# One load per half of the q and k weights, a pause of the loads behind x, and new orders of work in a two-block cross-attention kernel

### What is the reference?

```python
# block 0 (C=256, T=112 rows of tgt=x, J=375 rows of src=ctx, H=16 heads of 16, F=1024)
h1 = layernorm(tgt, ln1_g, ln1_b)
q, k, v = heads(split(h1 @ sa_wqkv, 3))
wei = softmax(masked(einsum('bhtd,bhsd->bhts', q, k) * C**-0.5, causal, padding))
result = tgt + merge(wei @ v) @ sa_wproj + sa_bproj
xq, xs = layernorm(result, ln2_g, ln2_b), layernorm(src, ln2_g, ln2_b)
k2, v2 = heads(split(xs @ ed_wkv, 2)); q2 = heads(xq @ ed_wq)
wei2 = softmax(einsum('bhtd,bhjd->bhtj', q2, k2) * C**-0.5)
result = result + merge(wei2 @ v2) @ ed_wproj + ed_bproj
result = result + relu(layernorm(tgt, ln3_g, ln3_b) @ ff_w1 + ff_b1) @ ff_w2 + ff_b2
# block 1 (one head of 256): x = result, y = ctx, mask [T, J]
q1, k1, v1 = x @ Wq.T + bq, y @ Wk.T + bk, y @ Wv.T + bv
out = softmax(where(mask == 0, -1e9, q1 @ k1.T)) @ v1 + x
```

### Which lines change?

The weights of q and k become one tensor `wqk` in two halves, one for each half of the output channels, each loaded by one 256 KB transfer. The order of loads is new: x, the two halves of `wqk`, then `wkT` and `yT` (one transfer each instead of two), y, `wv`, `w1`, and the mask last. SyncE waits until x has landed before it issues the third load and all later ones. TensorE computes k1 behind the self-attention scores, has two more warm-up matmuls, and all four lists and the bank table are new.

```diff
-WARM = (4, 3)
+WARM = (4, 3, 2)
...
 PE_ORDER = """
-    warm.0 warm.1 cT pad_s k1.0.0 k1.1.0 x_T.0 x_T.1 k1.1.1 k1.0.1 q.0 k.0 q.1 k.1 sa_s.0 sa_s.1 sa_s.2
-    sa_s.3 rows_s up.1 up.2 up.5 v up.3 up.4 sa_t.0 sa_t.1 sa_t.3 up.0 sa_t.2 sa_rT.0 sa_rT.1 sa_v.0 sa_v.1
-    sa_v.2 sa_v.3 y_T.0 proj.0 proj.1 y_T.1 up.6 k2.1.0 k2.0.0 k2.1.1 r_T.0 r_T.1 k2.0.1 q2.0 q2.1 up.7 x_s.0
-    v2.0 v2.2 x_t.0.0 v2.1 x_t.0.1 x_s.2 x_t.0.2 dn.0 dn.1 x_t.2.0 dn.2 x_s.1 x_t.0.3 x_t.2.1 x_t.2.2 dn.3
-    x_t.2.3 x_t.1.1 x_t.1.3 res_T x_s.3 x_v.2 x_v.0 x_t.1.2 x_t.1.0 x_t.3.3 x_t.3.1 s1_o x_rT.0 x_t.3.0
-    x_t.3.2 x_rT.1 x_v.1 x_v.3 proj2.0 proj2.1 v1.0 q1.0 q1.1 s1.0 s1.1 v1.1 v1.2 pT.0 pT.1 r2 out.0 out.1""".split()
+    warm.0 warm.1 cT warm.2 x_T.1 x_T.0 pad_s rows_s k.0 q.0 q.1 k.1 sa_s.0 sa_s.1 sa_s.2 sa_s.3 k1.0.0
+    k1.1.0 k1.0.1 k1.1.1 v sa_t.0 sa_t.1 up.6 sa_rT.0 up.3 sa_t.2 sa_t.3 up.1 sa_v.0 sa_v.1 sa_v.2 sa_v.3
+    sa_rT.1 proj.0 up.5 proj.1 y_T.0 y_T.1 up.2 up.7 up.4 up.0 k2.0.0 r_T.0 r_T.1 k2.0.1 q2.0 v1.0 x_s.0 q2.1
+    k2.1.0 k2.1.1 v2.2 x_t.0.1 x_t.0.2 x_s.2 x_t.0.0 dn.0 x_t.0.3 v2.1 dn.1 x_s.1 x_t.2.3 x_t.2.0 dn.2 dn.3
+    v2.0 x_s.3 x_v.0 x_t.1.1 x_t.2.1 x_t.1.0 x_t.1.2 x_rT.0 x_t.2.2 x_t.3.1 x_t.1.3 x_t.3.0 res_T x_t.3.2
+    x_t.3.3 x_rT.1 x_v.2 x_v.1 x_v.3 proj2.0 proj2.1 s1_o q1.0 q1.1 s1.0 s1.1 v1.2 v1.1 pT.0 r2 pT.1 out.0
+    out.1""".split()
 
 ACT_ORDER = """
-    sa_m.0 sa_m.1 sa_m.3 x1T.0 x3T.0 k1_e.0 q_e.0 k_e.0 k_e.1 sa_x.1 sa_x.0 sa_x.3 sa_x.2 sa_te.1 sa_te.3
-    sa_te.2 sa_rTe.0 up_e.5 up_e.3 sa_rTe.1 xsT.0 xsT.1 up_e.0 xqT.0 k2_e.1 k2_e.0 q2_e.0 x_x.0.0 x_x.0.3
-    x_x.0.1 x_x.0.2 v2_e.2 v2_e.0 v2_e.1 x_te.0.1 x_x.2.3 x_x.2.0 x_x.2.1 x_x.2.2 x_te.0.2 x_te.0.3 x_x.1.1
-    x_x.1.3 x_x.1.0 x_x.1.2 x_te.2.1 x_te.1.3 x_x.3.3 x_x.3.1 x_x.3.0 x_x.3.2 x_te.3.1 x_te.3.0 x_te.3.2
-    x_rTe.0 x_rTe.1 v1_e.0 q1_e.0 s1_x.0 v1_e.1 s1_x.1 v1_e.2 pT_e.1""".split()
+    chan x1T.0 x3T.0 rows_e sa_m.1 q_e.0 sa_x.0 sa_x.1 sa_x.2 sa_x.3 sa_te.1 sa_te.2 sa_te.3 sa_rTe.1 up_e.5
+    up_e.6 xsT.1 xsT.0 up_e.3 up_e.0 xqT.0 k2_e.0 v1_e.0 x_x.0.3 x_x.0.2 x_x.0.1 x_x.0.0 x_te.0.2 x_x.2.0
+    x_x.2.3 x_x.2.2 x_x.2.1 x_x.1.0 x_x.1.2 x_x.1.1 x_x.1.3 v2_e.0 x_x.3.0 x_x.3.1 x_te.1.0 x_x.3.2 x_te.1.2
+    x_x.3.3 x_te.2.2 x_te.3.0 x_te.1.3 pre2 q1_e.0 s1_x.0 s1_x.1 v1_e.1 pT_e.1 v1_e.2""".split()
 
 DVE_ORDER = """
-    x_st pad_b x_ag x_ep hide chan x_hat sa_m.2 x1T.1 k1_e.1 y_st q_e.1 y_ag x3T.1 y_ep sa_mx.1 sa_mx.3
-    sa_mx.0 up_e.1 sa_u.3 rows_e sa_mx.2 v_e sa_rx.0 sa_sm.3 up_e.4 sa_te.0 y_b sa_rx.1 y_hat.2 y_hat.0
-    y_hat.1 sa_ae.0 sa_ae.1 res r_st r_ag r_ep r_hat xqT.1 up_e.6 up_e.2 q2_e.1 x_mx.0.0 x_mx.0.3 up_e.7
-    x_mx.0.1 x_mx.0.2 x_te.0.0 x_mx.2.3 x_mx.2.0 x_mx.2.1 x_mx.2.2 x_te.2.0 x_mx.1.1 x_mx.1.3 x_mx.1.0
-    x_te.2.2 x_mx.1.2 res2 x_te.1.1 x_te.2.3 x_rx.0 pre2 x_mx.3.3 x_mx.3.1 x_mx.3.0 x_mx.3.2 x_te.1.2
-    x_te.1.0 x_te.3.3 x_rx.1 s1_f x_ae.0 x_ae.1 x2T q1_e.1 s1_mx pT_e.0 r2b l1_r fin""".split()
+    x_st x_ag x_ep x_hat pad_b x1T.1 hide x3T.1 sa_m.0 sa_m.2 sa_m.3 k_e.0 q_e.1 k_e.1 y_st sa_mx.0 sa_mx.2
+    sa_mx.1 sa_mx.3 sa_u.3 y_ag k1_e.1 y_ep v_e sa_rx.0 k1_e.0 sa_rTe.0 y_b sa_te.0 y_hat.0 sa_sm.3 sa_rx.1
+    up_e.1 sa_ae.0 y_hat.2 sa_ae.1 y_hat.1 res r_st r_ag r_ep up_e.4 r_hat up_e.7 up_e.2 xqT.1 q2_e.0
+    x_mx.0.3 x_mx.0.2 x_mx.0.1 x_mx.0.0 k2_e.1 q2_e.1 v2_e.2 x_mx.2.0 x_mx.2.3 x_mx.2.2 x_mx.2.1 v2_e.1
+    x_te.0.3 x_te.0.0 x_mx.1.0 x_mx.1.2 x_mx.1.1 x_te.2.0 x_mx.1.3 x_te.0.1 x_te.2.3 res2 x_rx.0 x_mx.3.0
+    x_mx.3.1 x_te.1.1 x_mx.3.2 x_rTe.0 x_mx.3.3 x_te.2.1 x_te.3.1 x_rx.1 x_te.3.2 x_rTe.1 x_te.3.3 x_ae.0
+    x_ae.1 x2T s1_f q1_e.1 s1_mx pT_e.0 r2b l1_r fin""".split()
 
 POOL_ORDER = """
-    x_rs y_rs xb r_rs""".split()
+    x_rs xb y_rs r_rs""".split()
 
 LOADS = """
-    x wkT.0 yT.0 yT.1 wkT.1 wk wq y w1 wv wproj wqT wq2 wproj2 wkv2 mask wvT w2""".split()
+    x wqk.1 wqk.0 wkT yT y wv w1 wkv2 wproj wproj2 wq2 w2 wvT wqT mask""".split()
 
 BANKS = [t.split() for t in (
-    "sa_s.0 sa_t.0 sa_t.2 sa_o.1 y_T.1 k2.0 x_s.0.0 x_t.0.0 x_s.2.0 x_t.2.0 x_s.1.0 x_s.3.0 x_rT.0",
-    "sa_s.1 sa_t.3 sa_o.0 x_s.0.1 x_s.2.1 x_s.1.1 x_s.3.1 x_t.3.1",
-    "sa_s.2 sa_rT.0 y_T.0 up.6 x_s.0.2 x_s.2.2 x_s.1.2 x_s.3.2 x_t.3.2 v1.2",
-    "sa_s.3 up.3 q2.0 x_s.0.3 x_s.2.3 x_s.1.3 x_t.1.1 x_s.3.3 x_t.3.3 x_rT.1",
-    "warm.1 k1.0 q.1 up.1 v sa_t.1 sa_rT.1 proj k2.1 up.7 x_t.0.1 dn res_T x_t.1.0 x_t.3.0 q1.1 v1.1 "
-    "pT.0 out",
-    "cT x_T.0 q.0 k.1 up.5 r_T.1 q2.1 v2.0 x_t.2.1 x_t.1.2 s1 pT.1",
-    "pad_s k1.1 k.0 up.2 v2.1 x_t.0.2 x_t.0.3 x_t.2.3 x_o.0 proj2 q1.0 r2",
-    "x_T.1 rows_s up.4 up.0 r_T.0 v2.2 x_t.2.2 x_t.1.3 x_o.1 v1.0",
+    "sa_s.0 v up.3 x_s.0.0 x_s.2.0 v2.1 x_s.1.0 x_s.3.0 x_t.1.2 res_T",
+    "sa_s.1 sa_t.2 sa_o.0 proj up.7 x_s.0.1 x_s.2.1 x_s.1.1 x_s.3.1 x_t.2.2 x_rT.1 q1.0",
+    "sa_s.2 y_T.0 k2.0 x_s.0.2 x_s.2.2 x_s.1.2 x_s.3.2 x_t.3.0 v1.1",
+    "sa_s.3 sa_t.0 sa_rT.1 q2.0 x_s.0.3 x_s.2.3 x_s.1.3 x_s.3.3 x_o.1 s1 r2",
+    "warm.1 rows_s k.1 k1.0 sa_t.3 sa_o.1 up.4 r_T.1 q2.1 dn x_t.2.1 x_t.3.2 pT.1",
+    "cT pad_s q.0 k1.1 up.6 up.2 v2.2 x_t.0.3 x_t.2.3 x_t.1.0 x_t.3.1 x_t.3.3 pT.0 out",
+    "warm.2 x_T.1 k.0 sa_rT.0 up.1 up.5 y_T.1 x_t.0.1 x_o.0 proj2 q1.1 v1.2",
+    "x_T.0 q.1 sa_t.1 up.0 r_T.0 v1.0 k2.1 x_t.0.2 x_t.0.0 x_t.2.0 v2.0 x_t.1.1 x_rT.0 x_t.1.3",
 )]
...
+        wqk = sb("wqk_sb", [P, CC, 2, CC, P])
...
             for s in LOADS:
+                if s == LOADS[2]:
+                    sp.wait_ge(loaded["x"], 16)
                 if s == "x":
                     load("x", x_in[:, :], x)
                 if s == "y":
                     y_rows = y_in[:, :, :].rearrange("p n c -> p (n c)")
                     load("y", y_rows[0:HEAVY, :], y_d[0:HEAVY, :])
                     load("y", y_rows[HEAVY:JC, :], y_d[HEAVY:JC, :])
-                if s in ("yT.0", "yT.1"):
+                if s == "yT":
+                    load("yT", yT[:, :, :].rearrange("p c n -> p (c n)"), yT_d)
+                if s in ("wqk.0", "wqk.1"):
                     n = int(s[-1])
-                    load(s, yT[:, n, :], yT_d[:, J * n:J * n + J])
-                if s in ("wkT.0", "wkT.1"):
-                    n = int(s[-1])
-                    load(s, wkT[:, n, :], wkT_d[:, C * n:C * n + C])
+                    load(s, wqk[:, n, :, :, :].rearrange("p w c n -> p (w c n)"), wqk_d[:, 2 * C * n:2 * C * n + 2 * C])
...
                 if kind in ("q", "k"):
                     once.wait_ge(x1T_set[0], 1)
                     once.wait_ge(x1T_set[1], 1)
-                    once.wait_ge(loaded["w" + kind], 16)
-                    t = opened(s)
-                    project(t[:, 0:T], wq if kind == "q" else wk, P * n, x1T).then_inc(filled[where[s]], 1)
+                    once.wait_ge(loaded[f"wqk.{n}"], 16)
+                    t = opened(s)
+                    project(t[:, 0:T], wqk[:, n, "qk".index(kind), :, :], 0, x1T).then_inc(filled[where[s]], 1)
...
-                    once.wait_ge(loaded[f"yT.{c}"], 16)
-                    once.wait_ge(loaded[f"wkT.{c}"], 16)
+                    once.wait_ge(loaded["yT"], 16)
+                    once.wait_ge(loaded["wkT"], 16)
...
-        "wq": by_chunk(wqkv[:, 0:C]),
-        "wk": by_chunk(wqkv[:, C:2 * C]),
+        "wqk": np.ascontiguousarray(wqkv[:, 0:2 * C].reshape(CC, P, 2, CC, P).transpose(1, 3, 2, 0, 4).reshape(P, -1)),
```

More of the change, by code:

```diff
@@ L131, in build_program @@
     yT_d = given("yT", [P, CC * J])
-    wkT_d = given("wkT", [P, CC * C])
+    wqk_d = given("wqk", [P, CC * 2 * C])
     pad = given("pad", [1, T], mybir.dt.from_np(np.dtype(bool)))
@@ L137, in build_program @@
     weights = {n: given(n, [P, w]) for n, w in (
-        ("wq", CC * C), ("wk", CC * C), ("wv", CC * C), ("wkv2", CC * 2 * C), ("wproj", CC * C), ("wq2", CC * C),
-        ("wqT", CC * C), ("wvT", CC * C), ("w1", CC * F), ("w2", FC * C), ("wproj2", CC * C))}
+        ("wv", CC * C), ("wkv2", CC * 2 * C), ("wproj", CC * C), ("wq2", CC * C),
+        ("wkT", CC * C), ("wqT", CC * C), ("wvT", CC * C), ("w1", CC * F), ("w2", FC * C), ("wproj2", CC * C))}
     out = nc.dram_tensor("out", [T, C], F32, kind="ExternalOutput").ap()
@@ L162, in build_program @@
         brow = sb("brow", [T, 2, C])
-        wq, wk, wv, wproj, wq2, wkT, wqT, wvT, wproj2 = (sb(n + "_sb", [P, CC, C]) for n in (
-            "wq", "wk", "wv", "wproj", "wq2", "wkT", "wqT", "wvT", "wproj2"))
+        wqk = sb("wqk_sb", [P, CC, 2, CC, P])
+        wv, wproj, wq2, wkT, wqT, wvT, wproj2 = (sb(n + "_sb", [P, CC, C]) for n in (
+            "wv", "wproj", "wq2", "wkT", "wqT", "wvT", "wproj2"))
         wkv2 = sb("wkv2_sb", [P, CC, 2 * C])
@@ L167, in build_program @@
         w2 = sb("w2_sb", [P, FC, C])
-        held = {"wq": wq, "wk": wk, "wv": wv, "wkv2": wkv2, "wproj": wproj, "wq2": wq2, "wqT": wqT, "wvT": wvT,
+        held = {"wv": wv, "wkv2": wkv2, "wproj": wproj, "wq2": wq2, "wkT": wkT, "wqT": wqT, "wvT": wvT,
                 "w1": w1, "w2": w2, "wproj2": wproj2}
@@ L248, in build_program @@
```

(5 more changed lines are left out.)

### What did one profiled run look like?

One profiled execution on the slowest core, in us unless ns is written; L12 is line 12 of the kernel. 1 busy time (PEld: TensorE's weight loads), 2 busy tenths in 40 slices (PEclk: granted clock), 3 DMA queues, 4 the chain that ended last, 5 costly groups with the idle time before them and its releaser, 6 DMA issues.

```text
span 61.2 us, 1204 instructions; the slowest of 8 cores (59.4 to 61.2 us)
## 1 busy us (share of the span) xinstructions
PE 53.7 (88%) x435; PEld 39.1 (64%) x435; DVE 35.7 (58%) x94; ACT 31.5 (51%) x106; POOL 4.4 (7%) x17
## 2 busy tenths in 40 slices
PE   2993979848999989999999999999999799999920
PEld 0321629643989868857688587598686589777600
DVE  3458150589586995545388096299999832230530
ACT  0636455105968555617349859199269800409100
POOL 5421000005040000030000000000000000000000
PEclk9999999998559999999999999999999999999999
DMA  0789999989999991000000000000000000000002
GB/s 0 181 50 287 315 260 260 310 230 300 348 313 321 369 364 59 5 0 0 0 0 11 0 0 0 0 0 0 0 0 0 11 0 0 0 0 0 0 0 75
DMA packets 2749, 6.23 MB, mean 102 GB/s; under 512 B 334, under 2 KB 1210, under 8 KB 2488
## 3 DMA queue, kind: packets, MB, share of 16 engines
q1 hardware_dynamic: 2698, 6.15, 34.0%
q10 hardware_dynamic: 46, 0.02, 0.2%
HBM read 6.05 MB, written 0.11 MB: 101 GB/s over the span
## 4 chain that ended last, share of the span: by engine, by line
PE 51%; DMA 16%; DVE 15%; SPq 7%; ACT 4%; issue 3%; DVEq 0%
DMA w_sb<-w 16%; PE psum L752 9%; PE psum L891 9%; SPq L282 7%; PE psum L905 4%; PE psum L867 4%; PE psum L920 4%; ACT x_p L455 4%; PE psum L927 3%; DVE x_over L687 3%; DVE sa_over L619 3%; DVE x_neg L672 3%; PE psum L989 3%; PE psum L970 2%; PE psum L939 2%
## 5 line engine op out<-in xcount | busy, mean ns | idle before, releaser
L455 ACT ACTIVATE x_p<-psum,x_neg 112x375 f32<-112x375 f32 x16 | 9.0, 574 | 4.2 <-DVE x_neg L672 4.2
L672 DVE TENSOR_REDUCE x_neg<-psum 112x1 f32<-112x375 f32 x16 | 7.8, 538 | 3.5 <-PE psum L920 3.5
L927 PEld LDWEIGHTS psum<-identf,x_p 112*125 112x125 f32 x48 | 6.3, 188 | 2.0 <-issue 0.7
L927 PE MATMUL psum<-identf,x_p 112*125 112x112 f32 x48 | 7.3, 284 | 0.0
L752 PEld LDWEIGHTS psum<-x3T,w_sb 128*128 128x128 f32 x32 | 5.3, 243 | 1.4 <-DMA w_sb<-w 1.1
L752 PE MATMUL psum<-x3T,w_sb 128*128 128x112 f32 x32 | 5.8, 336 | 0.3 <-DMA w_sb<-w 0.2
L403 ACT ACTIVATE sa_p<-psum,sa_neg 112x112 f32<-112x112 f32 x12 | 4.1, 360 | 3.3 <-DVE sa_neg L598 3.3
L460 ACT COPY x_pT<-psum 125x336 f32<-125x336 f32 x8 | 3.4, 455 | 1.6 <-PE psum L927 1.6
L677 DVE COPY x_pT<-psum 125x336 f32<-125x336 f32 x8 | 3.8, 500 | 0.8 <-PE psum L927 0.6
L905 PE MATMUL psum<-w_sb,hT 128*112 128x256 f32 x16 | 4.0, 379 | 0.0
L875 PE MATMUL psum<-yT_sb,wkT_sb 128*128 128x375 f32 x8 | 3.0, 500 | 1.0 <-DMA yT_sb<-yT 1.0
(11 more groups left out here) (145 smaller groups left out, 96.2 us busy)
## 6 DMA issues: line engine op xcount, KB each, us to landing
w_sb<-w SPq DMA_DIRECT2D x2, 1024.0 KB, 11.6
wq_sb<-wq SPq DMA_DIRECT2D x2, 256.0 KB, 7.6
wproj_sb<-wproj SPq DMA_DIRECT2D x2, 256.0 KB, 10.2
wkv_sb<-wkv SPq DMA_DIRECT2D x1, 512.0 KB, 11.9
yT_sb<-yT SPq DMA_DIRECT2D x2, 187.5 KB, 4.4
y_in<-y SPq DMA_DIRECT2D x1, 336.0 KB
wkT_sb<-wkT SPq DMA_DIRECT2D x2, 128.0 KB, 3.4
wk_sb<-wk SPq DMA_DIRECT2D x1, 256.0 KB, 4.9
```

Of the source, the lines that this page charges most:

```text
L455: act.activation(x_p[:, n, p, :], psum[0:T, where[t], 0:J], ACT.Exp, bias=x_neg[:, n, p:p + 1], accum_out=x_sum[:, n // 2, h:h + 1]).then_ ...
L672: dve.tensor_reduce(x_neg[:, n, p:p + 1], take(f"x_s.{n}.{p}")[0:T, 0:J], AX.X, ALU.max, negate=True)\
L927: last = tr(t[0:JC, T * j:T * j + T], x_p[:, n, p, JC * j:JC * j + JC], identf[0:T, 0:T])
```

### What were the times without the change?

| | us |
|---|---|
| time, median of 3 runs | 63.07 (62.47 to 63.65) |
| time of the profiled execution | 63.05 |
| its span, slowest core (all: 59.4 to 61.2) | 61.2 |
| TensorE matmul busy | 53.7 (88%) |
| VectorE / ScalarE / GpSimd busy | 35.7 / 31.5 / 4.4 |
| k1 matmuls (L875, 8 of 128x375) busy | 3.0 |
| k2 matmuls (L867, 8 of 128x375) busy | 2.9 |
| loads: bytes read | 6.05 MB |

### What was predicted before the run?

TensorE was taken as full from about 15 to 48 us, so only an earlier start of that stretch counts. Sum: 63.1 - 1.2 (earlier start) - 0.3 (half of k2) = 61.6 us, range 60.3 to 63.3 us.

### What happened to the run time?

The edit cost 1.1% of the run time.

The changed kernel takes 63.40 us (median of 20 runs, 62.59 to 64.08), the kernel before 62.81 us (median of 20 runs on the same occasions). The ratio is 1.0113, with a 95% interval from 1.0077 to 1.0149: slower by 1.1%. The profiled execution took 63.44 us; its slowest core has a span of 61.7 us, the others 59.8 to 61.2 us.

What follows compares the result with a forecast made beforehand.

Steps and rivals of the forecast that it cites:

- q and k start near 7 us, 2.3 us earlier: Front: with their weights right behind x, q and k start near 7 us instead of 9.30, some 2.3 us earlier.
- Its rival: Loads: pause behind x empties queues about 1 us; y, wv, w1 land 1 to 2 us later; 63.6 us, no own chance.
- The scores are complete near 10.7 us: Self-attention: VectorE evicts q and k ahead of y's statistics, so scores complete near 10.7 us instead of 13.7.
- y's statistics hold the first exponential at 13.1 us, 1.3 us earlier: Softmax start: y lands near 11.4 us again, statistics precede the first maximum; exponential at 13.1 us, 1.3 us earlier, not 3.
- TensorE computes k1 (3.0 us) in the shadow of the softmax, and what stands behind it is done 1.2 us earlier: Behind the scores: k1 runs to about 13.7 us, then v; work behind it at 14.9 us done about 1.2 us earlier.
- the idle times of the first 15 us: Front: no engine is full in the first 15 us; self-attention stands on loads and on steps that block their engine.
- Half of k2 taken out from ahead of the cross-attention gives 0.3 us: Ahead of the first cross-attention scores: half of k2 removed where VectorE is full, perhaps another 0.3 us.
- the forecast of about even: Tail of the kernel: about even, with no gain or loss counted in the sum.

Runs made afterwards that it cites:

- old front, new back: Kernel before with its loads and steps up to the self-attention scores kept, the changed kernel's orders and bank table behind them: 65.33 us, ratio 1.0264.

### Why was the prediction wrong?

Forecast was 61.6 us, 2.4% faster; measured is 1.1% slower, 63.40 us against 62.81.

**The main cause of the slowdown is SyncE's wait for x ahead of the third load.** That load is the second half of the q and k weights, which TensorE takes first (k.0 and q.0). It can be issued only when x has landed, at 3.24 us, and it lands at 8.27 us on the slowest core, where TensorE stands 1.72 us for it. Without the wait the same kernel takes 62.93 us, 0.8% faster than before (ratio 0.9924, 0.9880 to 0.9969); with the wait one load later, so that only this half is freed, 62.80 us, ratio 1.0012 (0.9976 to 1.0047). In both the slowest core's last write is 0.8 us earlier than with the wait (58.62 and 58.59 us for 59.43). The ratios differ by more than that, 1.9% and 1.0%, since the kernel before took 63.38 us on the chip of the first and 62.82 on that of the second. The wait brought little in return: x was there at 3.24 us on the slowest core, for 3.26 before, and 0.1 us earlier in the mean over the cores (3.1 us for 3.2, both against the kernel before and without the wait). The Trainium skill, page DMA: Bandwidth & Descriptors, section Anatomy of one DMA, SWDGE (gpsimd) path, says of transfers issued through GpSimd that a semaphore wait happens on the issuing sequencer ahead of dispatch, and that the transfer engines themselves only work off their queues; these loads are issued by SyncE, and there the trace agrees, as both halves are issued in 0.89 us with the wait behind them and in 2.42 us with it between them.

**Why the early start gave no 2% even without the wait: TensorE's work only changed places, and the part that now leads runs slowly.** That the wait is a cause is shown by taking it out; this second part is read from the traces, and no run isolates it. Five steps of the prediction, in order:

1. *q and k start near 7 us, 2.3 us earlier.* They started at 6.5 to 8.6 us, on the slowest core at 8.51 for 9.30 before. The prediction did name the pause, but as a delay of y, wv and w1; it overlooked that the third load is half of the very weights it had arriving early. Without the wait they start at 7.1 to 8.1 us. Its rival (the pause delays y, wv and w1, 63.6 us) came near the measured 63.40 us, but by loads other than the one that TensorE stood for.
2. *The scores are complete near 10.7 us.* Two cores of the profiled execution had them even earlier (9.7 us); four had their scores at 13.1 to 14.0 us, two at 11.6 and 12.3. There q and k took up to 3.75 us and the scores 1.85, for 2.04 and 1.22 on a fast core, up to 2.3 us more on the way to the softmax. On the slowest core the granted clock is 0.66 and 0.54 of full speed in the windows from 6 to 12 and 12 to 15 us, that is largely at 1.2 GHz. On another core matmuls just as long stand in a window recorded at 1.00. The slow cores are of two kinds. On the slowest the two matmuls just ahead of the 1.72 us of waiting took 1.06 us, as on a fast core, and q and k behind it 3.73: all four cores that stood for the late half of the weights had slow matmuls behind that wait, so the pause is read as costing more than the idle time. On two cores that did not stand for it, those two matmuls already took 2.00 us; without the pause, or with it one load later, there are five and three such cores. The Trainium skill, page TensorE: Matmul & The Clock Gate, Part 1, Seeing it yourself, warns that the recorded clock events are not fully reliable and are to be checked against a second measure; here the matmul durations (3.75 us for 16) had to do that. The kernel before had a slow stretch too: on seven of its eight cores the first four k1 matmuls took 2.87 us, for 1.53 on the eighth. It hit k1 and not q, k and the scores, which took 2.0 to 2.2 and 1.2 to 1.3 us. That moving k1 away brought the slow stretch onto q and k is how the traces read, but the warm-up matmuls and the order ahead of q and k changed with it and no run parts them; four more warm-up matmuls ahead of q and k did not end it (q and k still 3.59 us), so what sets its length was not found.
3. *y's statistics hold the first exponential at 13.1 us, 1.3 us earlier.* The mean over the cores is 14.0 us for 15.0 before, 1.0 us earlier: the mechanism was right on the fast cores. With these statistics moved behind the maxima the fast cores had their first exponential at 10.4 to 11.3 us. But the time is that of the slowest core, which stood on TensorE (scores complete at 14.02 us, exponential at 14.70), and the kernel did not move (ratio 1.0099). That edit also made the stretch behind the first exponential 0.4 us or more longer, so the ratio is no clean price of the wait for y; the first exponential of the slowest core, 14.76 us for 14.70, is.
4. *TensorE computes k1 (3.0 us) in the shadow of the softmax, and what stands behind it is done 1.2 us earlier.* This is the step that carried the forecast, and it failed on both kinds of core. Where q and k were slow, k1 ran from 13.4 or 13.9 to 16.3 or 17.1 us, while cores 1 and 5 before were already at up by 14.5 and 14.9 us. Where they were fast, k1 was done at 13.2 us, and then TensorE stood 2.00 us, since v goes into the bank of the first scores and waits until the exponentials have emptied it. Both kinds reach the first cross-attention scores at about the time of before (28.3 and 28.95 us, for 28.13 on core 1 before; 29.78 for 29.94 on the slowest cores). The prediction had read the idle times of the first 15 us as room, but k1 had been filling TensorE while the weights came.
5. *Half of k2 taken out from ahead of the cross-attention gives 0.3 us.* From the first cross-attention scores to the end it is 29.65 us for 29.08 before on the slowest cores: 0.6 us lost, not 0.3 gained, as the second half of k2 and of q2 now comes behind them (1.44 and 0.70 us) while TensorE is full. What the half took away ahead of them was in part filled again by the first third of v1 (1.04 us), which came there from the tail and which the prediction put at nothing. With the orders of before put back behind the same new front it is 29.08 us again; but that kernel computes more ahead of that point and core for core ended 0.5 us later (59.13 for 58.57 us), so the new orders behind the scores are not the cause of the slowdown, which was our first theory. With the front of before they cost 2.6% (ratio 1.0264), so neither mixture of front and back was better than the kernel before. The tail from proj2 on takes 8.9 us for 9.1, near the forecast of about even, with that third of v1 gone from it.

The sizes add up on the slowest cores: the end is at 59.43 us for 59.02, 0.4 us later, made of 0.2 us won before the first cross-attention scores and 0.6 us lost behind them. Of the 0.8 us that the wait costs, all lies in the first part.

### What carries over to other kernels?

When an engine is full from some point to nearly the end, moving its work from ahead of a step to behind it does not shorten anything by itself: count its idle time and its slow time ahead of that point, before and after, and forecast only the difference. When a pause is put into a stream of loads, look first at which load stands right behind the pause and who waits for it; here one place in the list was worth 1.0%. With eight cores, read the front on every core: a kernel is as slow as its slowest core, and what holds only the fast ones (here the wait for y) is not worth a fix.

### What was not expected of the hardware?

- TensorE ran slowly over q, k and the scores on most cores, on three of them for all of the 5.5 us from the first q or k matmul to the last score, with no idle time in between: 16 matmuls of 128x112 took 3.75 us (2.04 on fast cores) and the 32 of the scores 1.85 us (1.22), partly in windows whose granted clock is recorded as 1.00.
- Cores of one execution part early and widely: the scores were complete between 9.65 and 14.02 us, from the same program and the same arrival of x within 0.4 us.
- After 1.43 us of idle time at about 15 us (old front, new back) the next eight transposes took 1.66 us for 0.93 and the granted clock of the stretch from 14.9 to 22.1 us was 0.76.
